# Loading and projecting four blocks of x ahead of the first adjacency tile

## The chip, the cores and the metric

The kernel runs on one NeuronCore of a Trainium2 chip. The metric is the device time of one execution in microseconds, the median of the runs. TensorE (PE) multiplies, ScalarE (ACT) and VectorE (DVE) work on whole tiles element by element, GpSimd (POOL) does small powers and issues some DMAs, SyncE (SP) issues the large loads. Each has its own instruction stream, worked off in order, and they meet by semaphores.

## What is computed

Two graph layers over 8192 nodes with 128 features, each with a residual and a layer norm. `adj` is dense, 8192 x 8192 in fp32 (256 MB).

```python
neigh = adj @ x
h0 = x @ W_self.T + neigh @ W_neigh.T + b          # layer 0
x = _layernorm(x + h0)
A_t = adj + jnp.eye(n)                             # layer 1
D = A_t.sum(axis=1)
D_inv = jnp.where(D > 0, D ** (-0.5), 0)
A_norm = D_inv[:, None] * A_t * D_inv[None, :]
x = _layernorm(x + jax.nn.relu(A_norm @ (x @ W.T + b)))
```

(The two layers of the reference are written into one here, with `W`, `b` of each layer.)

## The kernel before

`adj` is cut into 16 x 16 tiles. A tile is 512 x 512, laid out as 128 partitions of 2048 numbers (8 KB rows, 1 MB). `STEPS` is a fixed list of 392 tile steps, `t` is the place in it: all of row 0 (t = 0 to 15), then row 1 and so on, some tiles used for both layers at once, and at the end tiles that layer 1 still lacks. In row 0 step t is the tile of column t.

fp32 products are made of rounded parts. ScalarE rounds a tile into `a_hi` (`round_tile`, line 277), VectorE subtracts it from the tile for the rest, `a_lo` (`rest_of_tile`, line 431), and TensorE adds into a PSUM bank the products of `a_hi` with the low and high part of the other operand (`high`, line 727, eight matmuls of 512 columns) and of `a_lo` with its high part (`low`, line 733, four). In row 0 the other operand of step t is block t of z = x @ W_neigh.T. There are 16 blocks of 512 nodes. A block of x (`x_t`, 256 KB, 2 KB rows) is loaded by SP into one of four places (`staged`: the tiles `h`, `x1`, `low_own` and the end of `raw`), projected by TensorE into one of four PSUM banks (`project_x`, line 720, recorded as eight matmuls), rounded by ScalarE into `z_hi` (`round_z`, line 264), and VectorE makes `z_lo` (`rest_of_z`, line 390). The semaphore `s_zp` (z_in_psum) counts projected blocks, `s_z` finished ones, `s_hi` rounded tiles, `s_lo` tiles whose rest is made. Tiles land in the four buffers of `raw` in turn; a buffer is loaded again when the rest of its tile is made (line 242).

Nothing but the program's text sets the order on an engine. In row 0 it is:

- SP: W_neigh, block 0, tile 0 in four loads of one quarter each (`s_chunk`, line 246), then for t = 1 to 15 block t and tile t.
- TensorE: six matmuls on zeros (`keep_busy`), block 0, four more on zeros, the high part of tile 0 quarter by quarter, block 1, the low part of tile 0, block 2, and then for t = 1, 2, ... tile t whole (high, wait for its rest, low) and block t+2.
- ScalarE: z of block 0, tile 0 by quarters (`round_first`), z of block 1, and then for t = 1, 2, ... tile t and z of block t+1.
- VectorE: the same order as ScalarE.

GpSimd waits at its start for the third projected block and then loads constants.

Of the kernel before, what the change touches and what calls it, by code (L numbers as in the profile page):

```python
# [12 lines left out]
P = 128  # L13
F = 128
MB = 512
KC = MB // P
NB = 16
SB = 4
TILE = KC * MB
RAW = 4  # L20
STAGED = 4
LAST = F - 1
EPS = 1e-5
TINY = 1.2e-38
# [69 lines left out]
def two_layers(nc, tiles, x_t, w0_t, w1_t, b0, b1, eye, out):  # L94
# [5 lines left out]
    out_v = out.rearrange("(i c p) f -> i p c f", c=KC, p=P)  # L100

    def loads(t):
        return t // RAW + (t % RAW > 0)

    def ended0(t):
        return [row for row in range(NB) if END0[row] == t]
# [14 lines left out]
    with ctx:  # L121
# [6 lines left out]
        def sem(name):  # L128
            return ctx.enter_context(nc.semaphore(name))
# [10 lines left out]
        raw = sb("raw", [P, RAW * TILE + MB])  # L140
# [28 lines left out]
        h_v, x1_v, g_raw = chunked(h[:, :]), chunked(x1[:, :]), chunked(wide[:, :])  # L169
        averager, w1_raw, b1_row = (low_own[:, n * F:(n + 1) * F] for n in range(3))  # L170
        staged = [h[:, :], x1[:, :], low_own[:, :], low_late]
        x1_back = z_hi[:, :, :, :].bitcast(fp32)
        low_back = z_lo[:, :, :, :].bitcast(fp32).rearrange("p j c f -> p j (c f)")
        sum_t = [acc_t, wide]
# [2 lines left out]
        def split(home, more, t):  # L177
            if SLOT[t] < 2:
# [14 lines left out]
        tr_v = chunked(ps_tr[:, :])  # L193

        s_warm = sem("zeros_ready")
        s_chunk = [sem(f"first_tile_chunk{c}_loaded") for c in range(KC)]
        s_hi0 = sem("first_tile_chunks_a_hi_ready")
        s_wnld, s_wn = sem("wn_loaded"), sem("wn_shifted")
        s_const, s_fill = sem("const_loaded"), sem("constants_filled")
        s_w, s_w1fill, s_w1ld, s_mean, s_w1 = (sem(n) for n in ("ws_ready", "w1_room_filled", "w1_loaded",  # L200
                                                                "w1_mean_in_psum", "w1_centred"))
        s_xs = [sem(f"x_staged{n}") for n in range(STAGED)]
        s_zp, s_zh, s_z = sem("z_in_psum"), sem("z_hi_ready"), sem("z_ready")
        s_raw = [sem(f"raw_loaded{n}") for n in range(RAW)]
# [23 lines left out]

        @block.sync
        def _(sp):  # L230
            def load_x(j):
                if j >= STAGED:
                    sp.wait_ge(s_zp, j - STAGED + 1)
                sp.dma_start(staged[j % STAGED], x_t[:, j * MB:(j + 1) * MB]).then_inc(s_xs[j % STAGED], 16)

            sp.dma_start(wn_t[:, :], w0_t[F:2 * F, :]).then_inc(s_wnld, 16)
            load_x(0)
            for t, (_, row, col) in enumerate(STEPS):
                if 0 < t < NB:
                    load_x(t)  # L240
                if t >= RAW:
                    sp.wait_ge(s_lo, t - RAW + 1)
                n = t % RAW
                if t == 0:
                    for c in range(KC):
                        sp.dma_start(raw[:, c * MB:(c + 1) * MB], tiles[0, :, c * MB:(c + 1) * MB]
                                     ).then_inc(s_chunk[c], 16)
                else:
                    sp.dma_start(raw[:, n * TILE:(n + 1) * TILE], tiles[row * NB + col, :, :]).then_inc(s_raw[n], 16)

            half = KC // 2
            for c in (0, half):
                sp.wait_ge(s_yhalf, c // half + 1)
                sp.dma_start(out_v[ROW_AT[-1], :, c:c + half, :], h2[(NB - 1) % RESULTS][:, c:c + half, :]
                             ).then_inc(s_ylast, 16)
            for n in range(RESULTS):
                sp.wait_ge(s_yst[n], 16 * len(range(n, NB - 1, RESULTS)))
            sp.wait_ge(s_ylast, 2 * 16)

        @block.scalar  # L260
        def _(act):
# [17 lines left out]
                                     ACT.Copy).then_inc(s_hi, 1)  # L279

            def round_first():
                for c in range(KC):
                    act.wait_ge(s_chunk[c], 16)
                    done = nc.scalar.activation(a_hi[:, 0, c, :], raw[:, c * MB:(c + 1) * MB], ACT.Copy)
                    done.then_inc(s_hi0 if c < KC - 1 else s_hi, 1)

# [57 lines left out]
                                                bias=shift2[:, n, c:c + 1], scale=rstd2[:, n, c:c + 1])  # L344
                done.then_inc(s_y, 1)

            round_z(0)
            round_first()
            round_z(1)
            for t in range(1, COUNT + 9):  # L350
                if t < COUNT:
                    round_tile(t)
                if t + 1 < NB:
                    round_z(t + 1)
                for row in ended0(t - 2):
                    copy_row(row)
                for row in owned(t - 2):
                    copy_own(row)
                for row in ended0(t - 3):
                    fetch_h(row)  # L360
                for k in ended1(t - 3):
                    if k < NB - 1:
                        relu(k)
                    else:
                        relu_last()
                for row in scaled(t - 1):
                    round_g(row)
                for k in ended1(t - 8):
                    if k < NB - 1:
                        finish(k)  # L370

        @block.vector
        def _(dve):
# [165 lines left out]
                    if c % 2 == 1:  # L539
                        done.then_inc(s_yhalf, 1)  # L540

            rest_of_z(0)
            rest_of_first()
            rest_of_z(1)
            for t in range(1, COUNT + 5):
                if t + 1 in DIAGONAL:
                    add_one(t + 1)
                if t < COUNT:
                    rest_of_tile(t)
                if t + 1 < NB:  # L550
                    rest_of_z(t + 1)
                if t == 6:
                    prepare_self()
                if t == NB + 1:
                    room_for_w1()
                if t == NB + 8:
                    centre_w1()
                for k in ended1(t - 1):
                    if k < NB - 1:
                        add_low(k)  # L560
                for n in grouped(t - 2):
                    copy_late(n)
                for row in ended0(t - 3):
                    measure(row)
                for k in ended1(t - 3):
                    if k < NB - 1:
                        residual(k)
                for k in ended1(t - 4):
                    if k < NB - 1:
                        measure_last(k)  # L570
                for row in scaled(t):
                    scale_g(row)
                for row in scaled(t - 1):
                    rest_of_g(row)
                for row in scaled(t - 2):
                    normalise(row)
                if t == COUNT:
                    last_row()

        @block.gpsimd  # L580
        def _(pool):
            pool.wait_ge(s_zp, 3)
            pool.dma_start(ws_t[:, :], w0_t[0:F, :]).then_inc(s_const, 16)
            pool.dma_start(ident[:, :], eye).then_inc(s_const, 16)
            pool.dma_start(b0_col[:, :], b0).then_inc(s_const, 16)
# [122 lines left out]
        def _(pe):  # L708
# [4 lines left out]
                                     start=True, stop=True)  # L713

            def project_x(j):
                pe.wait_ge(s_xs[j % STAGED], 16 * (j // STAGED + 1))
                if j >= len(ps_z):
                    pe.wait_ge(s_z, j - len(ps_z) + 1)
                for c in range(KC):
                    done = nc.tensor.matmul(ps_z[j % len(ps_z)][:, c, :], staged[j % STAGED][:, c * P:(c + 1) * P],  # L720
                                            wn_t[:, :], start=True, stop=True)
                done.then_inc(s_zp, 1)

# [43 lines left out]
            def first_tile():  # L767
                pe.wait_ge(s_z, 1)
                for c in range(KC):
                    if c < KC - 1:  # L770
                        pe.wait_ge(s_hi0, c + 1)
                    else:
                        pe.wait_ge(s_hi, 1)
                    for part in (z_lo, z_hi):
                        done = nc.tensor.matmul(acc0[:, :], part[:, 0, c, :], a_hi[:, 0, c, :],
                                                start=c == 0 and part is z_lo, stop=False)
                done.then_inc(s_hifree, 1)
                project_x(1)
                pe.wait_ge(s_lo, 1)
                low(acc0, 0, z_hi[:, 0, :, :], False).then_inc(s_lofree, 1)  # L780

# [65 lines left out]
            pe.wait_ge(s_warm, 1)  # L847
            keep_busy(6)
            pe.wait_ge(s_wn, 1)
            project_x(0)  # L850
            keep_busy(4)
            first_tile()
            project_x(2)
            for t in range(1, COUNT + 2):
                if t < COUNT:
                    kind, row, col = STEPS[t]
                    if kind in "FD":
                        layer0_tile(t, row, col, kind == "D")
                    elif kind == "L":
                        late_tile(t, col)  # L860
                    else:
                        last_tile(t, row, col)
                if t + 2 < NB:
                    project_x(t + 2)
                if t == NB + 6:
                    mean_of_w1()
                for row in ended0(t - 1):
                    turn_row(row)
                for k in ended1(t - 1):
                    if k < NB - 1:  # L870
                        project_row(k)
                    else:
                        project_last()
# [27 lines left out]
```

## Time and profile before

| | us |
|---|---|
| median of 3 runs (lowest, highest) | 1476.21 (1475.77, 1476.69) |
| the profiled execution | 1479.34 |
| its span in the profile | 1477.5 |
| TensorE busy in it | 1460.9 (99%) |
| VectorE busy | 1023.0 (69%) |
| ScalarE busy | 833.4 (56%) |

Busy time says how long an engine had an instruction in work. The span is what the trace covers; some 2 us of the execution lie around it. The trace gives, for each instruction, its start and length, the idle time of the engine before it and what ended that. A line number behind an engine is a line of the kernel.

### The profile page before, as it was taken

The numbers are of one execution on the slowest core, as the hardware profiler recorded it, in microseconds if no ns is written. First come the engines' busy times: TensorE is split into PE (matmuls) and PEld (weight loads), VectorE is DVE, ScalarE is ACT, GpSimd is POOL, SyncE is SP. The second block draws the span as 40 slices with busy tenths as digits, with TensorE's granted clock in tenths as the row PEclk, the third lists the DMA queues.
The fourth block names the chain that finished last, engine by engine and source line by source line (L and its number), as shares of the span: only waits on it lengthen the run. The fifth ranks groups of instructions, "written<-read, shape, count | busy, mean of one in ns | idle before, by whom it ended". The sixth has DMA issues, their size and how long they took to land.

```text
span 1477.5 us, 16370 instructions
## 1 busy us (share of the span) xinstructions
PE 1460.9 (99%) x6508; PEld 1197.1 (81%) x6508; DVE 1023.0 (69%) x897; ACT 833.4 (56%) x599; POOL 274.3 (19%) x269
## 2 busy tenths in 40 slices
PE   9999999999999999999999999999999999999996
PEld 7888888888888888788888888888888888888775
DVE  6888778677675866657574666665575556579997
ACT  5766656556463645445453554554554445557985
POOL 0022102022020202002020020010020022134874
PEclk9999999999999999999999999999999999999998
DMA  9999889888787877778686787787787779989995
GB/s 360 359 368 371 338 334 334 318 318 312 294 313 260 329 284 273 301 272 316 228 310 221 266 320 257 268 297 270 256 308 265 261 245 371 389 298 361 340 358 181
DMA packets 71052, 447.77 MB, mean 303 GB/s; under 512 B 8656, under 2 KB 9296, under 8 KB 20928
## 3 DMA queue, kind: packets, MB, share of 16 engines
q1 hardware_dynamic: 59872, 415.59, 76.0%
q0 software_dynamic: 11104, 31.14, 6.9%
q8 instruction: 51, 0.84, 0.2%
q14 instruction: 25, 0.20, 0.0%
HBM read 427.82 MB, written 18.61 MB: 302 GB/s over the span
## 4 chain that ended last, share of the span: by engine, by line
PE 87%; DVE 5%; DMA 4%; issue 2%; ACT 2%; POOL 1%; SPq 0%; DVEq 0%; ACTq 0%; POOLq 0%
PE acc L727 31%; PE acc L733 16%; PE own L727 15%; PE late L727 11%; PE own L733 7%; PE late L733 5%; DMA raw<-tiles 4%; DVE a_lo L431 2%; DVE g_lo L431 1%; ACT a_hi L277 1%; PE acc L741 1%; DVE stats L447 1%; PE ps_tr L749 0%; PE late L720 0%; ACT g_hi L277 0%
## 5 line engine op out<-in xcount | busy, mean ns | idle before, releaser
L431 DVE TENSOR_TENSOR a_lo<-raw,a_hi 128x2048 fp32r<-128x2048 f32 x359 | 821.0, 2289 | 422.6 <-ACT a_hi L277 421.0
L277 ACT ACTIVATE a_hi<-raw 128x2048 fp32r<-128x2048 f32 x359 | 688.2, 1918 | 564.7 <-PE own L727 318.3
L727 PE MATMUL acc<-a_hi,z_lo 128*128 128x512 f32 x1008 | 399.0, 396 | 1.3 <-ACT a_hi L277 1.3
L727 PE MATMUL acc<-a_hi,z_hi 128*128 128x512 f32 x1008 | 392.9, 390 | 0.0
L733 PE MATMUL acc<-a_lo,z_hi 128*128 128x512 f32 x1012 | 272.2, 391 | 0.5 <-DVE a_lo L431 0.5
L733 PEld LDWEIGHTS acc<-a_lo,z_hi 128*128 128x128 f32 x1012 | 189.2, 188 | 42.9 <-DVE a_lo L431 4.0
L727 PEld LDWEIGHTS acc<-a_hi,z_lo 128*128 128x128 f32 x1008 | 189.4, 188 | 42.4 <-issue 2.5
L727 PEld LDWEIGHTS acc<-a_hi,z_hi 128*128 128x128 f32 x1008 | 189.5, 188 | 40.0 <-issue 1.9
L727 PE MATMUL own<-a_hi,g_lo 128*128 128x512 f32 x492 | 191.8, 390 | 0.0
L727 PE MATMUL own<-a_hi,g_hi 128*128 128x512 f32 x492 | 191.5, 389 | 0.0
L727 PE MATMUL late<-a_hi,g_lo 128*128 128x512 f32 x332 | 132.3, 399 | 0.0
L733 PE MATMUL own<-a_lo,g_hi 128*128 128x512 f32 x492 | 132.0, 390 | 0.1
L727 PE MATMUL late<-a_hi,g_hi 128*128 128x512 f32 x332 | 129.4, 390 | 0.0
L733 PEld LDWEIGHTS own<-a_lo,g_hi 128*128 128x128 f32 x492 | 92.2, 188 | 20.3 <-DVE a_lo L431 1.3
L727 PEld LDWEIGHTS own<-a_hi,g_lo 128*128 128x128 f32 x492 | 92.4, 188 | 19.1
L727 PEld LDWEIGHTS own<-a_hi,g_hi 128*128 128x128 f32 x492 | 92.4, 188 | 19.0
L628 POOL DMA_DIRECT2D low_spill<-raw x23 | 20.3, 881 | 436.1 <-DVE raw L485 436.1
L733 PE MATMUL late<-a_lo,g_hi 128*128 128x512 f32 x332 | 88.8, 390 | 0.0
L431 DVE TENSOR_TENSOR g_lo<-raw,g_hi 128x2048 fp32r<-128x2048 f32 x32 | 72.9, 2282 | 5.6 <-ACT g_hi L277 5.6
L277 ACT ACTIVATE g_hi<-raw 128x2048 fp32r<-128x2048 f32 x32 | 61.2, 1916 | 24.9 <-DMA raw<-tiles 15.1
L727 PEld LDWEIGHTS late<-a_hi,g_lo 128*128 128x128 f32 x332 | 62.3, 188 | 14.5 <-issue 1.7
L727 PEld LDWEIGHTS late<-a_hi,g_hi 128*128 128x128 f32 x332 | 62.4, 188 | 14.3 <-issue 1.7
(166 smaller groups left out, 1037.2 us busy)
## 6 DMA issues: line engine op xcount, KB each, us to landing
raw<-tiles SPq DMA_DIRECT2D x391, 1024.0 KB, 6.0
low_spill<-raw POOLq DMA_DIRECT2D x24, 256.0 KB, 6.2
wide<-x_t POOLq DMA_DIRECT2D x16, 256.0 KB, 5.6
x_spill<-x POOLq DMA_DIRECT2D x16, 256.0 KB, 5.0
z_lo<-low_spill POOLq DMA_DIRECT2D x16, 256.0 KB, 8.7
low_spill<-low_own POOLq DMA_DIRECT2D x15, 256.0 KB, 5.9
z_hi<-x_spill POOLq DMA_DIRECT2D x15, 256.0 KB, 7.3
h<-x_t SPq DMA_DIRECT2D x4, 256.0 KB, 9.1
```

What stands on the lines that cost most here:

```text
L277: nc.scalar.activation(a_hi_at[t], raw[:, n * TILE:(n + 1) * TILE].rearrange("p (c m) -> p c m", c=KC), ACT.Copy).then_inc(s_hi, 1)
L431: nc.vector.tensor_tensor(a_lo_at[t], raw[:, n * TILE:(n + 1) * TILE].rearrange("p (c m) -> p c m", c=KC), a_hi_at[t].bitcast(fp32), ALU.s ...
L447: done = nc.vector.bn_stats(stats[:, room, c, :], from_h[:, c, :])
L628: pool.dma_start(low_spill[row, :, :], low_late, accum_op=ALU.add).then_inc(s_latest, 16)
L727: done = nc.tensor.matmul(bank[:, :], part[:, c, :], a_hi_at[t][:, c, :], start=first and c == 0 and part is lo, stop=False)
L733: done = nc.tensor.matmul(bank[:, :], hi[:, c, :], a_lo_at[t][:, c, :], start=False, stop=final and c == KC - 1)
L741: nc.tensor.matmul(acc[row % 2][:, :], ws_t[:, :], wide[:, :], start=False, stop=True).then_inc(s_row, 1)
```

## The change

The first four blocks of x are loaded in two loads (blocks 0 and 1, blocks 2 and 3; 4 KB rows) into the fourth buffer of `raw`, ahead of the first tile, and all four are projected ahead of it. The first tile comes in one load of 8 KB rows; ScalarE and VectorE still work on it by quarters. Blocks 4 to 15 come one by one as before, block t+2 ahead of tile t, for t = 2 to 13. The load of tile 3, whose buffer holds the four blocks, waits for four projected blocks. In the loops over t, TensorE, ScalarE and VectorE each handle block t+3 behind tile t.

```diff
--- before.py
+++ after.py
@@ -19,6 +19,9 @@
 TILE = KC * MB
 RAW = 4
 STAGED = 4
+
+AHEAD = 4
+PAIR = 2
 LAST = F - 1
 EPS = 1e-5
 TINY = 1.2e-38
@@ -100,7 +103,7 @@
     out_v = out.rearrange("(i c p) f -> i p c f", c=KC, p=P)
 
     def loads(t):
-        return t // RAW + (t % RAW > 0)
+        return t // RAW + 1
 
     def ended0(t):
         return [row for row in range(NB) if END0[row] == t]
@@ -169,6 +172,7 @@
         h_v, x1_v, g_raw = chunked(h[:, :]), chunked(x1[:, :]), chunked(wide[:, :])
         averager, w1_raw, b1_row = (low_own[:, n * F:(n + 1) * F] for n in range(3))
         staged = [h[:, :], x1[:, :], low_own[:, :], low_late]
+        ahead = raw[:, (RAW - 1) * TILE:RAW * TILE]
         x1_back = z_hi[:, :, :, :].bitcast(fp32)
         low_back = z_lo[:, :, :, :].bitcast(fp32).rearrange("p j c f -> p j (c f)")
         sum_t = [acc_t, wide]
@@ -193,12 +197,12 @@
         tr_v = chunked(ps_tr[:, :])
 
         s_warm = sem("zeros_ready")
-        s_chunk = [sem(f"first_tile_chunk{c}_loaded") for c in range(KC)]
         s_hi0 = sem("first_tile_chunks_a_hi_ready")
         s_wnld, s_wn = sem("wn_loaded"), sem("wn_shifted")
         s_const, s_fill = sem("const_loaded"), sem("constants_filled")
         s_w, s_w1fill, s_w1ld, s_mean, s_w1 = (sem(n) for n in ("ws_ready", "w1_room_filled", "w1_loaded",
                                                                 "w1_mean_in_psum", "w1_centred"))
+        s_ahead = [sem(f"first_x_pair{n}_loaded") for n in range(AHEAD // PAIR)]
         s_xs = [sem(f"x_staged{n}") for n in range(STAGED)]
         s_zp, s_zh, s_z = sem("z_in_psum"), sem("z_hi_ready"), sem("z_ready")
         s_raw = [sem(f"raw_loaded{n}") for n in range(RAW)]
@@ -228,25 +232,27 @@
 
         @block.sync
         def _(sp):
+            def load_pair(n):
+                at = slice(n * PAIR * MB, (n + 1) * PAIR * MB)
+                sp.dma_start(ahead[:, at], x_t[:, at]).then_inc(s_ahead[n], 16)
+
             def load_x(j):
-                if j >= STAGED:
+                if j >= AHEAD + STAGED:
                     sp.wait_ge(s_zp, j - STAGED + 1)
                 sp.dma_start(staged[j % STAGED], x_t[:, j * MB:(j + 1) * MB]).then_inc(s_xs[j % STAGED], 16)
 
             sp.dma_start(wn_t[:, :], w0_t[F:2 * F, :]).then_inc(s_wnld, 16)
-            load_x(0)
+            for n in range(AHEAD // PAIR):
+                load_pair(n)
             for t, (_, row, col) in enumerate(STEPS):
-                if 0 < t < NB:
-                    load_x(t)
+                if 2 <= t < NB - AHEAD + 2:
+                    load_x(t + AHEAD - 2)
+                if t == RAW - 1:
+                    sp.wait_ge(s_zp, AHEAD)
                 if t >= RAW:
                     sp.wait_ge(s_lo, t - RAW + 1)
                 n = t % RAW
-                if t == 0:
-                    for c in range(KC):
-                        sp.dma_start(raw[:, c * MB:(c + 1) * MB], tiles[0, :, c * MB:(c + 1) * MB]
-                                     ).then_inc(s_chunk[c], 16)
-                else:
-                    sp.dma_start(raw[:, n * TILE:(n + 1) * TILE], tiles[row * NB + col, :, :]).then_inc(s_raw[n], 16)
+                sp.dma_start(raw[:, n * TILE:(n + 1) * TILE], tiles[row * NB + col, :, :]).then_inc(s_raw[n], 16)
 
             half = KC // 2
             for c in (0, half):
@@ -279,8 +285,8 @@
                                      ACT.Copy).then_inc(s_hi, 1)
 
             def round_first():
-                for c in range(KC):
-                    act.wait_ge(s_chunk[c], 16)
+                act.wait_ge(s_raw[0], 16)
+                for c in range(KC):
                     done = nc.scalar.activation(a_hi[:, 0, c, :], raw[:, c * MB:(c + 1) * MB], ACT.Copy)
                     done.then_inc(s_hi0 if c < KC - 1 else s_hi, 1)
 
@@ -344,14 +350,15 @@
                                                 bias=shift2[:, n, c:c + 1], scale=rstd2[:, n, c:c + 1])
                 done.then_inc(s_y, 1)
 
-            round_z(0)
+            for j in range(AHEAD - 1):
+                round_z(j)
             round_first()
-            round_z(1)
+            round_z(AHEAD - 1)
             for t in range(1, COUNT + 9):
                 if t < COUNT:
                     round_tile(t)
-                if t + 1 < NB:
-                    round_z(t + 1)
+                if t + AHEAD - 1 < NB:
+                    round_z(t + AHEAD - 1)
                 for row in ended0(t - 2):
                     copy_row(row)
                 for row in owned(t - 2):
@@ -539,16 +546,17 @@
                     if c % 2 == 1:
                         done.then_inc(s_yhalf, 1)
 
-            rest_of_z(0)
+            for j in range(AHEAD - 1):
+                rest_of_z(j)
             rest_of_first()
-            rest_of_z(1)
+            rest_of_z(AHEAD - 1)
             for t in range(1, COUNT + 5):
                 if t + 1 in DIAGONAL:
                     add_one(t + 1)
                 if t < COUNT:
                     rest_of_tile(t)
-                if t + 1 < NB:
-                    rest_of_z(t + 1)
+                if t + AHEAD - 1 < NB:
+                    rest_of_z(t + AHEAD - 1)
                 if t == 6:
                     prepare_self()
                 if t == NB + 1:
@@ -579,7 +587,7 @@
 
         @block.gpsimd
         def _(pool):
-            pool.wait_ge(s_zp, 3)
+            pool.wait_ge(s_zp, AHEAD + 2)
             pool.dma_start(ws_t[:, :], w0_t[0:F, :]).then_inc(s_const, 16)
             pool.dma_start(ident[:, :], eye).then_inc(s_const, 16)
             pool.dma_start(b0_col[:, :], b0).then_inc(s_const, 16)
@@ -713,11 +721,16 @@
                                      start=True, stop=True)
 
             def project_x(j):
-                pe.wait_ge(s_xs[j % STAGED], 16 * (j // STAGED + 1))
+                if j < AHEAD:
+                    pe.wait_ge(s_ahead[j // PAIR], 16)
+                    block = ahead[:, j * MB:(j + 1) * MB]
+                else:
+                    pe.wait_ge(s_xs[j % STAGED], 16 * (j // STAGED))
+                    block = staged[j % STAGED]
                 if j >= len(ps_z):
                     pe.wait_ge(s_z, j - len(ps_z) + 1)
                 for c in range(KC):
-                    done = nc.tensor.matmul(ps_z[j % len(ps_z)][:, c, :], staged[j % STAGED][:, c * P:(c + 1) * P],
+                    done = nc.tensor.matmul(ps_z[j % len(ps_z)][:, c, :], block[:, c * P:(c + 1) * P],
                                             wn_t[:, :], start=True, stop=True)
                 done.then_inc(s_zp, 1)
 
@@ -775,7 +788,6 @@
                         done = nc.tensor.matmul(acc0[:, :], part[:, 0, c, :], a_hi[:, 0, c, :],
                                                 start=c == 0 and part is z_lo, stop=False)
                 done.then_inc(s_hifree, 1)
-                project_x(1)
                 pe.wait_ge(s_lo, 1)
                 low(acc0, 0, z_hi[:, 0, :, :], False).then_inc(s_lofree, 1)
 
@@ -847,10 +859,10 @@
             pe.wait_ge(s_warm, 1)
             keep_busy(6)
             pe.wait_ge(s_wn, 1)
-            project_x(0)
-            keep_busy(4)
+            for j in range(AHEAD):
+                project_x(j)
+            keep_busy(2)
             first_tile()
-            project_x(2)
             for t in range(1, COUNT + 2):
                 if t < COUNT:
                     kind, row, col = STEPS[t]
@@ -860,8 +872,8 @@
                         late_tile(t, col)
                     else:
                         last_tile(t, row, col)
-                if t + 2 < NB:
-                    project_x(t + 2)
+                if t + AHEAD - 1 < NB:
+                    project_x(t + AHEAD - 1)
                 if t == NB + 6:
                     mean_of_w1()
                 for row in ended0(t - 1):
```

ScalarE around tiles 1 to 3 in the kernel before (the banks late0, late1, ps_tr and own hold blocks 0, 1, 2, 3, then 4, 5 and so on; a_hi<-raw of 128x2048 is a whole tile):

```order
L264 ACTIVATE z_hi<-late1 128x4x127 [waits z_in_psum]
L277 ACTIVATE a_hi<-raw 128x2048 [waits raw_loaded1]
L264 ACTIVATE z_hi<-ps_tr 128x4x127 [waits z_in_psum]
L277 ACTIVATE a_hi<-raw 128x2048 [waits a_lo_ready,a_hi_multiplied,raw_loaded2]
L264 ACTIVATE z_hi<-own 128x4x127 [waits z_in_psum]
L277 ACTIVATE a_hi<-raw 128x2048 [waits a_lo_ready,a_hi_multiplied,raw_loaded3]
```

and in the changed kernel:

```order
L270 ACTIVATE z_hi<-own 128x4x127 [waits z_in_psum]
L283 ACTIVATE a_hi<-raw 128x2048 [waits raw_loaded1]
L270 ACTIVATE z_hi<-late0 128x4x127 [waits z_in_psum]
L283 ACTIVATE a_hi<-raw 128x2048 [waits a_lo_ready,a_hi_multiplied,raw_loaded2]
L270 ACTIVATE z_hi<-late1 128x4x127 [waits z_in_psum]
L283 ACTIVATE a_hi<-raw 128x2048 [waits a_lo_ready,a_hi_multiplied,raw_loaded3]
```

Between tiles 1 and 2 stood block 2 and now stands block 4; between tiles 2 and 3 stood block 3 and now stands block 5.

TensorE before, from the low part of tile 0 to the block behind tile 1 (L733 low parts, L727 high parts, L720 projections):

```order
L733 MATMUL acc0<-a_lo,z_hi 128x512 [waits a_lo_ready]
L733 MATMUL acc0<-a_lo,z_hi 128x512 x3
L720 MATMUL ps_tr<-wn_t,low_own 128x128 [waits x_staged2]
L720 MATMUL ps_tr<-wn_t,low_own 128x128 x3
L727 MATMUL acc0<-a_hi,z_lo 128x512 [waits a_hi_ready,z_ready]
...
L733 MATMUL acc0<-a_lo,z_hi 128x512 [waits a_lo_ready]
L733 MATMUL acc0<-a_lo,z_hi 128x512 x3
L720 MATMUL own<-wn_t,raw 128x128 [waits x_staged3]
L720 MATMUL own<-wn_t,raw 128x128 x3
```

and in the changed kernel (L746 low parts, L740 high parts, L733 projections):

```order
L746 MATMUL acc0<-a_lo,z_hi 128x512 [waits a_lo_ready]
L746 MATMUL acc0<-a_lo,z_hi 128x512 x3
L740 MATMUL acc0<-a_hi,z_lo 128x512 [waits a_hi_ready,z_ready]
...
L746 MATMUL acc0<-a_lo,z_hi 128x512 [waits a_lo_ready]
L746 MATMUL acc0<-a_lo,z_hi 128x512 x3
L733 MATMUL late0<-wn_t,h 128x128 [waits z_ready,x_staged0]
L733 MATMUL late0<-wn_t,h 128x128 x3
```

Behind the low part of tile 0 stood block 2 and now stands nothing; behind that of tile 1 stood block 3 and now stands block 4. Blocks 0 to 3 have moved ahead of tile 0.

## Rows read from the trace of the kernel before

**Rows 1.** The page, busy time of each engine (us, share, instructions)

```profile
PE 1460.9 (99%) x6508; PEld 1197.1 (81%) x6508; DVE 1023.0 (69%) x897; ACT 833.4 (56%) x599; POOL 274.3 (19%) x269
```

**Rows 2.** Chain of waits by time, 12 to 23 us (start, length, piece)

```profile
4.03 8.40 DMA raw<-tiles
...
12.45 1.92 ACT a_hi L277
...
14.40 2.30 DVE a_lo L431
...
16.74 1.21 PE acc L733 x4
17.96 0.89 PE own L720 x8
18.85 1.85 PE acc L727 x8
20.70 0.92 PE acc L733 x4
21.61 0.89 PE late L720 x8
```

**Rows 3.** The same view from 60 to 70 us

```profile
60.91 0.91 PE acc L733 x4
61.81 0.91 PE own L720 x8
...
67.52 1.20 PE acc L733 x4
```

**Rows 4.** Timeline, ScalarE, 12.3 to 19.6 us (start, length, instruction, idle before)

```profile
12.45 1.91 ACT L277 ACTIVATE a_hi<-raw 128x2048 fp32r<-128x2048 f32 x1 [0.21 <-DMA raw<-tiles]
...
15.62 1.92 ACT L277 ACTIVATE a_hi<-raw 128x2048 fp32r<-128x2048 f32 x1 [0.69 <-DMA raw<-tiles]
18.88 0.60 ACT L264 ACTIVATE z_hi<-own 128x508 fp32r<-128x508 f32 x1 [1.35 <-PE own L720]
19.38 1.91 ACT L277 ACTIVATE a_hi<-raw 128x2048 fp32r<-128x2048 f32 x1
```

**Rows 5.** Windows: from:to, sum, busy by engine, clock, DMA share, GB/s

```profile
5.00:10.00 5.00, 4.47 (x17) 2.73 (x15) 2.60 (x5) 3.01 (x5) 0.00 (x0) 1.00 0.98 327
10.00:15.00 5.00, 4.18 (x25) 3.38 (x25) 1.95 (x4) 3.06 (x3) 0.40 (x1) 1.00 1.02 421
...
20.00:60.00 40.00, 40.00 (x221) 34.29 (x220) 32.46 (x29) 26.51 (x23) 0.00 (x0) 1.00 1.00 391
```

**Rows 6.** Timeline of the start: first projection, last three quarters of tile 0

```profile
4.18 1.91 PE L720 MATMUL late<-wn_t,h 128*128 128x128 f32 x8
...
8.02 1.92 ACT L284 ACTIVATE a_hi<-raw 128x512 fp32r<-128x512 f32 x3 [0.78 <-DMA raw<-tiles]
```

**Rows 7.** Timeline, TensorE, and windows around its longest idle time

```profile
1450.08 0.39 PE L727 MATMUL acc<-g_hi,g_lo 128*128 128x512 f32 x1
1450.32 0.39 PE L727 MATMUL acc<-g_hi 128*128 128x512 f32 x1
1452.66 1.20 PE L733 MATMUL acc<-g_lo,g_hi 128*128 128x512 f32 x4 [1.96 <-DVE g_lo L431]
...
1454.58 0.63 PE L727 MATMUL acc<-a_hi,g_hi 128*128 128x512 f32 x1
1455.00 0.63 PE L727 MATMUL acc<-a_hi,g_lo 128*128 128x512 f32 x1
...
1454.15:1457.57 3.42, 3.42 (x10) 2.64 (x9) 3.38 (x11) 3.39 (x6) 0.27 (x1) 0.50 0.76 295
1457.57:1461.00 3.43, 3.43 (x20) 2.96 (x19) 3.43 (x2) 1.87 (x5) 3.43 (x2) 1.00 0.02 10
```

## The prediction

> **What bounds the kernel now.** First the page's busy times [rows 1]: TensorE is busy 99% of the span, so nearly every microsecond that its stream loses anywhere is lost at the end, and the question is only where it starves. Then the chain of waits in order of time. Up to 16.74 us the chain runs over the load of tile 1 (issued 4.03, landed 12.43), its rounding by ScalarE and the rest by VectorE; from 16.74 on it is TensorE alone, piece after piece [rows 2], up to 62.7 us [rows 3]. In that stretch each tile of row 0 costs TensorE its high part, its low part and one projection of a block of x, 1.85 + 0.92 + 0.89 = 3.66 us [rows 2]; from the low part of tile 1 (16.74) to that of tile 13 (60.91) it is 44.17 us, or 3.68 us a tile [rows 2, 3]. TensorE is busy 40.00 of 40.00 us from 20 to 60 [rows 5].
>
> Why it can be so dense is seen in ScalarE's stream [rows 4]. The rounding of tile 1 starts at 12.45, of tile 2 at 15.62, of tile 3 at 19.38. The rounding of a projected block stands between two tiles, and the block it needs was projected one tile earlier: the z_hi at 18.88 (block 3) stands behind the rounding of tile 2 and asks only for TensorE's work up to tile 1. ScalarE is one tile ahead of TensorE, so its 1.35 us of waiting there cost nothing.
>
> **The start.** Before, tile 1 stood behind x block 0, tile 0 and block 1. After, it stands behind blocks 0 to 3 and tile 0, so 0.52 MB more; at the 421 GB/s of the stretch from 10 to 15 us [rows 5] that is 1.25 us. Against it stand the larger rows. The stretch from 5 to 10 us, with 2 KB rows, moved 327 GB/s at a full DMA share, that from 10 to 15, mostly 8 KB rows, 421 [rows 5]. If all of that difference is due to the rows, the 1.57 MB of tile 0 and the first two blocks save 4.8 - 3.7 = 1.1 us; if it is due to the start itself, nothing. So tile 1 lands 0.15 to 1.25 us later, at 12.6 to 13.7, and tile 0, a tile's 2.5 us ahead of it, at 10.1 to 11.2. I take 10.6.
>
> From there ScalarE rounds four quarters (0.64 us each, 1.92 for three [rows 6]), then block 3 (0.60), then tile 1 (1.91), and VectorE needs 2.30 for the rest [rows 2, 4]. The low part of tile 1 can start 2.56 + 0.60 + 1.91 + 2.30 + 0.07 = 7.44 us after tile 0 landed: 18.0 (17.5 to 18.6) against 16.74. TensorE has then one projection more behind it (0.89) than before. By itself this would be +1.3 - 0.9 = +0.4 us, between -0.1 and +1.0.
>
> By the Trainium skill, DMA: Bandwidth & Descriptors, Rules for kernel authors, small transfers are to be made one large one, which speaks for this part of the change; the trace's 327 against 421 GB/s agrees in sign, and it is the upper end of the saving above.
>
> **The moved projections.** This is the large term. In the order of the changed kernel TensorE projects block t+3 behind tile t's low part, where it projected block t+2 before. ScalarE and VectorE, however, now take block t+3 right behind the rounding of tile t, where they took block t+1. The distance between making a block and asking for it was one tile and is now none. So ScalarE, in front of the rounding of tile t+1, waits for z_in_psum t+4, which comes only when TensorE has finished tile t whole. Queued behind that wait is the rounding of tile t+1, and VectorE and TensorE wait for that.
>
> The length of this loop can be read off the trace, because block 3 before was in just that position to tile 1: rounding of tile 1 at 12.45, its rest at 14.40, low part at 16.74, projection of block 3 at 17.96 [rows 2], z_hi at 18.88, next tile's rounding at 19.38 [rows 4]. That is 6.93 us from one rounding to the next, with nothing in it that could overlap. It holds for t = 1 to 12 (blocks 4 to 15), twelve times. From 18.0 the low part of tile 13 then starts at 18.0 + 12 x 6.93 = 101.2, where it was 60.91. From there to the low part of tile 15 before takes 6.61 us [rows 3]; after, block 15 is already projected and TensorE has 0.92 + 1.85 + 0.92 + 1.85 = 5.5 us of work, with VectorE's 2.30 a tile below it: -1.1. Sum at full clock: +1.3 + (83.2 - 44.2) - 1.1 = **+39.2 us**. Nothing gives it back, since TensorE has no idle time to fill in later rows [rows 1].
>
> The loads have slack in this: 1.31 MB per 6.93 us is 189 GB/s, less than half of what rows 5 show. SP's new wait ahead of tile 3's load (four blocks projected, about 9 us) and GpSimd's wait for six blocks, which comes to stand behind tile 2 (about 27 us), hold only loads wanted tens of microseconds later. The two keep-busy matmuls fewer are cover for a wait for data and cost nothing if the wait is longer than they are.
>
> **The clock.** TensorE now works 1.85 + 0.92 + 0.89 = 3.66 us of 6.93 and idles some 2.6 us in one piece. The trace has one such place: an idle time of 1.96 us ahead of 1452.66, after which the granted clock reads 0.50 (1.2 GHz) for 3.42 us from 1454.15, and 512-column matmuls start 0.43 us apart instead of 0.23 [rows 7]. A stretch like that does 1.7 us less work. If it lies over low part and projection it costs the loop all of it; over the high part, which at half clock ends 1.97 + 3.4 = 5.4 us after the rounding began where VectorE is done at 4.3, it costs 1.1 us. If the clock stays at half throughout, the loop grows by 1.1 + 0.9 + 1.0 = 3.0 us (the projection took 1.91 us at the cold start and 0.89 later [rows 6, 2]). So the term is between 0 and 12 x 3.0 = 36 us. I take one low stretch in most rounds, 1.25 us a round on average, **+15 us**, since the idle piece is longer than the one that brought the clock down, while the busy half may hold or restore it in some rounds.
>
> By the Trainium skill, TensorE: Matmul & The Clock Gate, HAM oscillation, a loop of short matmul bursts and waits starts each burst at the low clock; rows 7 agree for a single gap. By that rule alone every round's burst would begin at half clock and the time would be near the upper rival below.
>
> **Sum.** +39.2 + 15 = +54 us. The profiled execution took 1479.34 us (span 1477.5), which gives 1533.5 for such a one; it lay 3.1 us above the median of the runs, 1476.21, and on that the change comes to **1530 us**.
>
> **The rivals.** (a) The loop, with the clock held at full throughout: 1476.2 + 39 = 1515. For it: 3.66 us of dense work in each round, and the clock reads 1.00 from 5 to 15 us, where TensorE was idle for 1.35 us in all [rows 5]; against it rows 7. (b) The loop with the clock at half throughout: 1515 + 36 = 1551. Against it: at 1457.57, after one dense stretch, the clock was back [rows 7]. (c) The loop in part only: if ScalarE got some rounds ahead, the price falls by 3.3 us a round. Nothing in the order does that. (d) On the other side: ScalarE isn't held, because a block is always in PSUM when asked for. Then only the start is left, 1476.2 + 0.4 = 1476.6 (1475.2 to 1477.2), no change or slightly faster. It decides at whether TensorE projects block t+3 before it has to wait for tile t's rest; the listing puts it behind, so this would need my reading of the semaphore's count to be wrong.
>
> **How the numbers follow.** The loop with a clock that falls in part of the rounds 0.52 (1518 to 1546, likeliest 1530), clock full 0.26 (1513 to 1518), clock at half 0.12 (1546 to 1555), loop in part 0.05 (1480 to 1512), not held 0.05 (1475 to 1477.5). The range from 1513 to 1550 leaves out the last two and half of the third, some 0.16. A change of under 0.2% (3 us) can hardly be measured here, and counts as the same. Faster by more 0.02, within 0.03, slower 0.95.
>
> **What would show it.** Right: from about 18 to 100 us TensorE's busy share falls to about half; ScalarE's longest waits are z_hi for a projection, some 4 to 5 us twelve times; the roundings in row 0 lie 6.9 us apart or more; the granted clock reads 0.50 in some windows there; low part of tile 15 starts near 107 us plus the clock's share. Wrong: roundings 3.7 us apart in row 0, or a clock that never leaves 1.00, or a loss that stands anywhere behind row 0.

## The result and the profile after

| | before | after |
|---|---|---|
| median (lowest, highest), us | 1476.45 (1475.77, 1479.53), 4 runs | 1519.49 (1518.13, 1519.83), 4 runs |
| profiled execution, us | 1479.34 | 1519.51 |
| its span, us | 1477.5 | 1517.7 |

The changed kernel is 43.0 us slower, ratio 1.0287 (95% interval 1.0274 to 1.0301). The page's busy times of the changed kernel, against [rows 1]:

```profile
PE 1470.5 (97%) x6506; PEld 1199.6 (79%) x6506; DVE 1023.6 (67%) x897; ACT 833.0 (55%) x599; POOL 277.8 (18%) x269
```

TensorE is busy 9.6 us longer with the same matmuls but for two on zeros, and idle for 47 us of the span where it was 17. The page's slices of TensorE's busy time, before and after, show where: each digit is a slice of some 38 us in tenths, and the loss is in the first three.

```profile
PE   9999999999999999999999999999999999999996
PE   7679999999999999999999999999999999999997
```

The chain of waits of the changed kernel in order of time, against [rows 2]. The first held round and an ordinary one behind it:

```profile
15.10 2.30 DVE a_lo L438
...
17.45 1.19 PE acc L746 x4
18.64 0.91 PE late L733 x8
...
20.06 1.91 ACT a_hi L283
...
42.88 1.91 ACT a_hi L283
...
44.81 2.30 DVE a_lo L438
...
47.16 1.20 PE acc L746 x4
48.36 0.91 PE late L733 x8
49.26 0.02 issue
49.28 0.04 ACT z_hi L270
49.33 0.45 issue
49.77 1.91 ACT a_hi L283
...
104.75 1.20 PE acc L746 x4
...
110.49 0.91 PE acc L746 x4
```

Where before the chain was TensorE alone, it now goes round all three engines: rounding 1.91, rest 2.30, low part 1.20, projection 0.91, and 0.5 us until the next rounding starts, 6.89 us from 42.88 to 49.77. The low part of tile 13 starts at 104.75 and that of tile 15 at 110.49, where it was 67.52 [rows 3]: +43.0 us. So at the end of row 0 the whole difference of the medians, 43.0 us, is there, and there is no sign that rows 1 to 15 and the last steps add anything. The spans of the two traces differ by 40.2 us only, since the profiled execution before lay 2.9 us above its median: from the low part of tile 15 to the end it took 1410.0 us, the changed one 1407.2, and the profiled executions of all kernels here lie between 1406 and 1412.

ScalarE's timeline in the changed kernel, against [rows 4]: in front of each z_hi it waits 4.5 us and more for TensorE, where it waited 1.35.

```profile
13.15 1.91 ACT L283 ACTIVATE a_hi<-raw 128x2048 fp32r<-128x2048 f32 x1
19.57 0.59 ACT L270 ACTIVATE z_hi<-late 128x508 fp32r<-128x508 f32 x1 [4.50 <-PE late L733]
20.06 1.90 ACT L283 ACTIVATE a_hi<-raw 128x2048 fp32r<-128x2048 f32 x1
27.61 0.59 ACT L270 ACTIVATE z_hi<-late 128x508 fp32r<-128x508 f32 x1 [5.64 <-PE late L733]
28.10 1.90 ACT L283 ACTIVATE a_hi<-raw 128x2048 fp32r<-128x2048 f32 x1
35.49 0.59 ACT L270 ACTIVATE z_hi<-ps_tr 128x508 fp32r<-128x508 f32 x1 [5.50 <-PE ps_tr L733]
```

There are twelve such waits. Eight rounds take 6.9 us. Four are longer (the roundings lie at 20.06, 28.10, 35.98, and later at 84.31, 92.43, 100.47: 8.04, 7.88, 8.12 and 8.04 us). The windows of the changed kernel tell why (sum; busy us of TensorE's matmuls, its weight loads, VectorE, ScalarE and GpSimd; granted clock, DMA share, GB/s):

```profile
22.99:26.40 3.41, 3.41 (x10) 2.64 (x9) 1.30 (x1) 0.00 (x0) 0.00 (x0) 0.50 0.43 151
26.40:29.82 3.42, 1.17 (x9) 0.94 (x8) 0.69 (x1) 2.21 (x2) 1.94 (x4) 1.00 0.90 341
29.82:33.23 3.41, 3.08 (x7) 2.51 (x8) 2.29 (x1) 0.18 (x1) 0.91 (x2) 0.50 0.28 98
33.23:87.84 54.61, 32.86 (x161) 25.07 (x160) 24.16 (x23) 19.14 (x16) 0.00 (x0) 1.00 0.51 183
...
94.67:98.08 3.41, 3.41 (x9) 2.63 (x9) 1.98 (x1) 0.00 (x0) 0.00 (x0) 0.50 0.15 19
```

In the long rounds the granted clock stands at 0.50 (1.2 GHz) for 3.4 us (a fourth such stretch is that from 87.84 to 91.26). From 33.2 to 87.8 us it stays at 1.00, though TensorE idles 2.6 us in every round there and is busy only 32.86 of 54.61 us.

### The profile page after: what moved, and what is told of

Read it like the earlier page. It is cut to its first block, busy times and chain, and to the rows that moved or that the text cites. A ratio compares the mean times of both kernels' runs of the same rounds, so it can differ in the third digit from the quotient of the medians.

```text
span 1517.7 us, 16361 instructions
## 1 busy us (share of the span) xinstructions
PE 1470.5 (97%) x6506; PEld 1199.6 (79%) x6506; DVE 1023.6 (67%) x897; ACT 833.0 (55%) x599; POOL 277.8 (18%) x269
## 4 chain that ended last, share of the span: by engine, by line
PE 85%; DVE 7%; ACT 3%; DMA 3%; issue 2%; POOL 0%; DVEq 0%; SPq 0%; ACTq 0%
PE acc L740 29%; PE acc L746 16%; PE own L740 15%; PE late L740 10%; PE own L746 7%; PE late L746 5%; DVE a_lo L438 4%; ACT a_hi L283 3%; DMA raw<-tiles 2%; DVE g_lo L438 1%; PE acc L754 1%; PE late L733 1%; DVE stats L454 1%; PE ps_tr L762 0%; PE ps_tr L733 0%
## 5 line engine op out<-in xcount | busy, mean ns | idle before, releaser
L740 PE MATMUL acc<-a_hi,z_lo 128*128 128x512 f32 x1008 | 400.8, 398 | 31.0 <-ACT a_hi L283 30.9
L740 PE MATMUL acc<-a_hi,z_hi 128*128 128x512 f32 x1008 | 395.2, 392 | 0.0
L746 PE MATMUL acc<-a_lo,z_hi 128*128 128x512 f32 x1012 | 274.9, 394 | 2.8 <-DVE a_lo L438 2.2
L740 PEld LDWEIGHTS acc<-a_hi,z_lo 128*128 128x128 f32 x1008 | 190.3, 189 | 74.4 <-issue 35.3
L746 PEld LDWEIGHTS acc<-a_lo,z_hi 128*128 128x128 f32 x1012 | 189.6, 189 | 49.5 <-DVE a_lo L438 9.8
L740 PEld LDWEIGHTS acc<-a_hi,z_hi 128*128 128x128 f32 x1008 | 190.7, 189 | 40.8 <-issue 1.9
L740 PE MATMUL own<-a_hi,g_lo 128*128 128x512 f32 x492 | 191.6, 389 | 0.0
L740 PE MATMUL own<-a_hi,g_hi 128*128 128x512 f32 x492 | 191.4, 389 | 0.0
L740 PE MATMUL late<-a_hi,g_lo 128*128 128x512 f32 x332 | 132.2, 398 | 0.0
L746 PE MATMUL own<-a_lo,g_hi 128*128 128x512 f32 x492 | 131.8, 390 | 0.2
L740 PE MATMUL late<-a_hi,g_hi 128*128 128x512 f32 x332 | 129.3, 389 | 0.0
L746 PEld LDWEIGHTS own<-a_lo,g_hi 128*128 128x128 f32 x492 | 92.1, 188 | 20.2 <-DVE a_lo L438 1.2
L740 PEld LDWEIGHTS own<-a_hi,g_hi 128*128 128x128 f32 x492 | 92.4, 188 | 19.1
L740 PEld LDWEIGHTS own<-a_hi,g_lo 128*128 128x128 f32 x492 | 92.3, 188 | 19.1
L746 PE MATMUL late<-a_lo,g_hi 128*128 128x512 f32 x332 | 88.8, 389 | 0.0
L740 PEld LDWEIGHTS late<-a_hi,g_hi 128*128 128x128 f32 x332 | 62.3, 188 | 14.4 <-issue 1.7
L740 PEld LDWEIGHTS late<-a_hi,g_lo 128*128 128x128 f32 x332 | 62.3, 188 | 14.5 <-issue 1.7
```

Source lines behind the costliest of these rows:

```text
L740: done = nc.tensor.matmul(bank[:, :], part[:, c, :], a_hi_at[t][:, c, :], start=first and c == 0 and part is lo, stop=False)
L746: done = nc.tensor.matmul(bank[:, :], hi[:, c, :], a_lo_at[t][:, c, :], start=False, stop=final and c == KC - 1)
```

## Experiments

**1. One block ahead again, TensorE's side.** All the new loads stay.

```diff
             keep_busy(2)
             first_tile()
+            project_x(AHEAD)
...
-                if t + AHEAD - 1 < NB:
-                    project_x(t + AHEAD - 1)
+                if t + AHEAD < NB:
+                    project_x(t + AHEAD)
```

> The changed kernel with all its loads and the same work, but TensorE projects block t+4 behind tile t (block 4 behind tile 0) where it projected block t+3, so that ScalarE again asks for a block one tile after it was made. Theory (the whole loss is that TensorE makes a block exactly when ScalarE asks for it): roundings in row 0 lie 3.6 to 3.7 us apart, no clock fall, time 1475.5 us (1474.5 to 1477). Rival (the new loads or the first tile in one load carry a part): the time stays 3 us or more above 1476.5, with waits for raw or x in the first 20 us.

Measured: 1475.54 us against 1475.92 before on the same chip, ratio 0.9999 (0.9989 to 1.0009). The 43 us are gone, and only the distance between making and asking for a block was changed, back to one tile. ScalarE's timeline of this kernel has the short waits again, and roundings 3.6 to 3.7 us apart:

```profile
19.25 0.60 ACT L270 ACTIVATE z_hi<-late 128x508 fp32r<-128x508 f32 x1 [1.27 <-PE late L733]
19.75 1.91 ACT L283 ACTIVATE a_hi<-raw 128x2048 fp32r<-128x2048 f32 x1
...
23.39 1.91 ACT L283 ACTIVATE a_hi<-raw 128x2048 fp32r<-128x2048 f32 x1
```

**2. The same from the other side.** TensorE's stream stays as changed; ScalarE and VectorE take each block one tile later. The edit is the same in both engines' code; ScalarE's:

```diff
-            for j in range(AHEAD - 1):
+            for j in range(AHEAD - 2):
                 round_z(j)
             round_first()
-            round_z(AHEAD - 1)
+            round_z(AHEAD - 2)
...
-                if t + AHEAD - 1 < NB:
-                    round_z(t + AHEAD - 1)
+                if t + AHEAD - 2 < NB:
+                    round_z(t + AHEAD - 2)
```

> The changed kernel with TensorE's stream as it is, but ScalarE and VectorE take block t+2 behind tile t where they took block t+3 (and block 2 behind the first tile). The distance of one tile comes back from the other side. Theory: roundings in row 0 3.6 to 3.7 us apart, 1475.5 us (1474 to 1477). Rival (it is TensorE's changed stream, not the pairing of both, that costs): 1500 or more.

Measured: 1475.22 us against 1476.5 before on the same chip, ratio 0.9993 (0.9983 to 1.0002). ScalarE's timeline:

```profile
22.10 0.60 ACT L270 ACTIVATE z_hi<-late 128x508 fp32r<-128x508 f32 x1 [1.24 <-PE late L733]
22.59 1.91 ACT L283 ACTIVATE a_hi<-raw 128x2048 fp32r<-128x2048 f32 x1
```

The next rounding starts at 26.22, 3.6 us later. Neither stream costs anything by itself; only the pair of them does. This kernel has the lowest median of all kernels here, but its interval holds 1, so it isn't shown to be faster than the kernel before.

**3. The fault put into the kernel before**, whose loads stay old.

```diff
             first_tile()
-            project_x(2)
...
-                if t + 2 < NB:
-                    project_x(t + 2)
+                if t + 1 < NB:
+                    project_x(t + 1)
```

> The kernel before with its old loads, but TensorE projects block t+1 behind tile t where it projected t+2. The distance from making to asking is none, as in the changed kernel, for t = 1 to 14. Theory: 14 rounds of 6.9 us instead of 3.7, +45 us, and 1.1 us more for each round in which the clock falls: 1522 to 1530. Rival (the loads make the loss): 1476 to 1480.

Measured: 1524.97 us against 1475.92 before, ratio 1.0329 (1.0315 to 1.0343), +49.1 us. In the trace the low part of tile 15 starts at 115.63, 48.1 us later than before. Fourteen held rounds of 6.9 us where there were 3.63 make 45.8 us of it, and 2.3 us are the clock, which fell twice near the end of the row; the last microsecond up to the measured 49.1 is within the interval. ScalarE's timeline:

```profile
18.64 0.59 ACT L264 ACTIVATE z_hi<-ps_tr 128x508 fp32r<-128x508 f32 x1 [4.52 <-PE ps_tr L720]
19.13 1.90 ACT L277 ACTIVATE a_hi<-raw 128x2048 fp32r<-128x2048 f32 x1
...
26.03 1.90 ACT L277 ACTIVATE a_hi<-raw 128x2048 fp32r<-128x2048 f32 x1
```

The same 4.5 us of waiting and the same 6.90 us round stand in a kernel without any of the new loads.

**4. Half the rounds held.**

```diff
-                if t + AHEAD - 1 < NB:
+                if t == 6:
                     project_x(t + AHEAD - 1)
+                ahead_by = AHEAD if t >= 6 else AHEAD - 1
+                if t + ahead_by < NB:
+                    project_x(t + ahead_by)
```

> The changed kernel, held for tiles 1 to 6; behind tile 6 TensorE projects two blocks and stays one block ahead from then on. Theory (the loss is so much per held round, 3.2 us, and no round behind them repeats it): 6 x 3.2 = 19 us and 0 to 3 us for the clock: 1494 to 1499. Rival (a loss once for all, or one that holds on): near 1476 or near 1519.

Measured: 1496.5 us against 1475.92 of before, ratio 1.0135 (1.0121 to 1.0149), +20.6 us. Six held rounds, in two of which the clock fell, give about half of the loss of twelve. The change of pace is in ScalarE's timeline:

```profile
50.13 1.90 ACT L283 ACTIVATE a_hi<-raw 128x2048 fp32r<-128x2048 f32 x1
56.54 0.59 ACT L270 ACTIVATE z_hi<-late 128x508 fp32r<-128x508 f32 x1 [4.50 <-PE late L733]
57.03 1.90 ACT L283 ACTIVATE a_hi<-raw 128x2048 fp32r<-128x2048 f32 x1
58.83 0.59 ACT L270 ACTIVATE z_hi<-ps_tr 128x508 fp32r<-128x508 f32 x1
...
67.13 0.59 ACT L270 ACTIVATE z_hi<-late 128x508 fp32r<-128x508 f32 x1 [1.26 <-PE late L733]
67.62 1.91 ACT L283 ACTIVATE a_hi<-raw 128x2048 fp32r<-128x2048 f32 x1
```

**5. The clock's share.** Eight matmuls on zeros behind each projection of the changed kernel's loop.

```diff
                 if t + AHEAD - 1 < NB:
                     project_x(t + AHEAD - 1)
+                    keep_busy(8)
```

> The changed kernel with eight matmuls on zeros into the unused bank acc1 behind each projection of row 0 (1.8 us in an idle time of 2.6 us). Theory (idle time brings the clock down in four of twelve rounds, 1.1 us each): granted clock 1.00 throughout row 0, all rounds 6.9 us, 1519.5 - 4.5 = 1515 us. Rival (the four long rounds have another cause, or the filler stands in the way of the next high part): 1519 or more.

Measured: 1514.80 us, ratio to before 1.025 (1.0235 to 1.0265), 4.7 us below the changed kernel's 1519.49; the two ran on different chips, and taken against the kernel before on each (1475.92 and 1476.45) it is 38.9 against 43.0, so 4.1 us. TensorE's timeline, the window of 20 to 100 us, and ScalarE's roundings of tiles 1 and 13 in this kernel:

```profile
19.75 2.09 PE L720 MATMUL acc<-g_hi 128*128 128x512 f32 x8
22.58 0.47 PE L740 MATMUL acc<-a_hi,z_lo 128*128 128x512 f32 x1 [0.73 <-ACT a_hi L283]
...
20.00:100.00 80.00, 69.42 (x323) 51.84 (x323) 36.10 (x31) 30.40 (x25) 2.83 (x5) 1.00 0.52 193
...
13.62 1.91 ACT L283 ACTIVATE a_hi<-raw 128x2048 fp32r<-128x2048 f32 x1
...
96.45 3.70 ACT L283 ACTIVATE a_hi<-raw 128x2048 fp32r<-128x2048 f32 x2
```

The filler fits in front of the next high part, the clock reads 1.00 from 20 to 100 us and every round takes 6.9 us. The twelve rounds take 82.8 us (13.62 to 96.45) where they took 87.3 (13.15 to 100.47). So the clock's share was some 4.5 us, and it came from TensorE's idle time. The five runs of this kernel lie between 1511.35 and 1514.87 us, so the times alone give this share no better than to a few microseconds; the traces give it more closely.

**6 to 8. The loads.** The last question was what the new loads do by themselves. Run 6 is the kernel before with the first tile in one load:

```diff
-                if t == 0:
-                    for c in range(KC):
-                        sp.dma_start(raw[:, c * MB:(c + 1) * MB], tiles[0, :, c * MB:(c + 1) * MB]
-                                     ).then_inc(s_chunk[c], 16)
-                else:
-                    sp.dma_start(raw[:, n * TILE:(n + 1) * TILE], tiles[row * NB + col, :, :]).then_inc(s_raw[n], 16)
+                sp.dma_start(raw[:, n * TILE:(n + 1) * TILE], tiles[row * NB + col, :, :]).then_inc(s_raw[n], 16)
```

> The kernel before with the first tile in one load of 8 KB rows, nothing else changed. Theory A (2 KB rows and many loads slow the first 10 us, 327 GB/s against 428 in the changed kernel): tile 0 lands near 7 us, tile 1 near 10 instead of 12.4, low part of tile 1 near 14.5 instead of 16.7, 1474.5 us. Theory B (the slowness belongs to the start, whatever the rows): tile 1 near 12.4 and 1476.

Run 7 is run 1 with the first tile in four loads again (the same edit the other way round), run 8 is run 1 with the first four blocks of x in four loads:

```diff
-PAIR = 2
+PAIR = 1
```

> As the run that is one block ahead, but the first tile again in four loads of 2 KB rows. Theory A: its last quarter lands 1 to 2 us later than the 8.8 us of the whole load, tile 1 near 12.5 to 13; the low part of tile 1 up to 1 us later; time within 1 us of 1475.5. Theory B: tile 1 lands at 11.3 as with the whole load.

> As the run that is one block ahead, but the first four blocks in four loads of 2 KB rows instead of two of 4 KB rows. Block 0 lands earlier (3.8 us instead of 5.0), so TensorE has less idle time before it. Theory A: tile 1 lands 0.2 to 0.6 us later than 11.3; time within 1 us of 1475.5. Theory B (the pairs made the start quick): tile 1 lands at 12.5 or later.

Measured, with tile 1's landing as its issue plus the time to landing, and the GB/s of the window from 5 to 10 us:

| | median us | ratio to before | tile 1 lands | 5 to 10 us |
|---|---|---|---|---|
| before | 1476.5 | | 12.4 | 327 |
| run 6, before with tile 0 whole | 1476.72 | 1.0000 (0.9990 to 1.0011) | 10.5 | 402 |
| run 1, pairs and tile 0 whole | 1475.54 | 0.9999 (0.9989 to 1.0009) | 11.1 | 428 |
| run 7, pairs, tile 0 in quarters | 1477.35 | 0.9998 (0.9987 to 1.0010) | 13.4 | 295 |
| run 8, single blocks, tile 0 whole | 1475.75 | 0.9999 (0.9986 to 1.0013) | 13.2 | 350 |

(Run 1 was on another chip, with 1475.92 for before.) The windows from 5 to 15 us of run 7, with 2 KB rows for tile 0:

```profile
5.00:10.00 5.00, 4.90 (x23) 4.93 (x24) 1.17 (x2) 1.19 (x2) 0.00 (x0) 1.00 0.96 295
10.00:15.00 5.00, 4.71 (x24) 3.77 (x24) 3.89 (x7) 4.40 (x7) 0.00 (x0) 1.00 1.02 424
```

and of run 1:

```profile
5.00:10.00 5.00, 5.00 (x29) 5.00 (x30) 1.29 (x2) 1.50 (x3) 0.00 (x0) 1.00 1.03 428
10.00:15.00 5.00, 4.69 (x24) 3.14 (x24) 4.10 (x8) 4.64 (x7) 0.00 (x0) 1.00 1.01 410
```

Fewer and larger loads in the start bring tile 1 in some 2 us earlier, whichever of the two is made larger: 12.4 against 10.5 (tile 0 in the kernel before), 13.4 against 11.1 (tile 0, run 7 against run 1), 13.2 against 11.1 (the blocks, run 8 against run 1). In run 8 the rival came true, theory B: the pairs matter as much as the whole tile. How much of it is the length of the rows isn't shown, since the number of loads changes with it: with fewer loads ahead of it tile 1 is also issued earlier, at 2.6 us instead of 4.03 in run 6.

Theory A holds for run 6 in tile 1's landing (10.5, expected near 10), but not behind it: the low part of tile 1 starts at 15.96, where 14.5 was expected and 16.74 was measured before, and the time is no shorter. ScalarE's timeline of run 6 shows where the gain goes:

```profile
11.19 0.59 ACT L258 ACTIVATE z_hi<-late 128x508 fp32r<-128x508 f32 x1 [1.71 <-PE late L714]
11.68 1.90 ACT L271 ACTIVATE a_hi<-raw 128x2048 fp32r<-128x2048 f32 x1
...
22.67 1.92 ACT L271 ACTIVATE a_hi<-raw 128x2048 fp32r<-128x2048 f32 x1 [0.33 <-DMA raw<-tiles]
...
27.72 1.92 ACT L271 ACTIVATE a_hi<-raw 128x2048 fp32r<-128x2048 f32 x1 [0.66 <-DMA raw<-tiles]
```

Tile 1 lies there from 10.5 us, but ScalarE first has to take block 1, which TensorE projects only behind the high part of tile 0. So the rounding of tile 1 starts only 0.8 us earlier than before, and later roundings wait for their loads; the load of the tile rounded at 27.72 was issued at 15.93 and took 11.8 us. TensorE, freed early, meets a supply of tiles that isn't ahead yet. Row 1 starts there at 70.0 us, before at 69.6. In runs 1 and 2, where the changed loads stand with the distance of one tile, the low part of tile 15 starts at 66.8 and 66.5 us, before at 67.52: the change as it was meant gains 0.8 to 1.0 us in the trace, too little to be seen in the time.

## Why the prediction was right, and where it was off

**The moved projections** were the cause. Predicted: twelve rounds of 6.93 us instead of 3.68. The trace shows twelve, of 6.90 us where the clock is full. Runs 1 and 2 take the loss away from either side, run 3 makes it in the old kernel, run 4 halves it.

**The exit**, predicted at -1.1 us: from the low part of tile 13 to that of tile 15 it is 5.74 us, before 6.61, so -0.9.

**The clock** was mis-sized: +15 us against some 4.5 (four long rounds, 1.1 + 1.0 + 1.2 + 1.1 us above 6.90; run 5 gives 4.1 to 4.7). The mechanism was there, and the price of a fall over the high part, 1.1 us, was near what the falls cost, 1.0 to 1.2; the one from 87.84 on, which lies over the low part and the projection, cost 1.2 too and not the 1.7 priced for it. What was wrong is how often it falls. The 15 us of the sum would have needed nine falls at its dearest price, 1.7 us, and more than twelve at 1.1; there were four. The step that failed is "one low stretch in most rounds, since the idle piece is longer than the one that brought the clock down" [rows 7]. The trace has eight rounds of twelve with 2.6 us idle and the clock at 1.00. One gap followed by a fall doesn't say that each such gap is followed by one. The prediction drew here on the Trainium skill, TensorE: Matmul & The Clock Gate, HAM oscillation, where every burst begins at the low clock. The loop described there has bursts shorter than the waits between them, a condition that the prediction left out; here TensorE was busy 32.86 of 54.61 us, 4.2 us of a round, with one idle piece of 2.6 us. In this loop the measurement decides against the rule as the prediction put it: no fall in 54.6 us. The forecast of 1530 lay 10.5 us too high by this term; the rival with the clock at full, 1515, lay 4.5 too low, by the falls that there were.

**The start** came out near, but from two sizes that were off and cancelled. Tile 0 was to land at 10.1 to 11.2 us and landed at 8.8; tile 1 at 12.6 to 13.7 and landed at 11.3. The saving by larger rows was bounded at 1.1 us from the rates of [rows 5]; tile 1 landed 1.1 us earlier than before with 0.52 MB (1.25 us) more ahead of it, so it was some 2.4. Against it stood what the sum left out, the slow first projections ahead of tile 0: the first two took 3.75 us together, 1.9 each, where one takes 0.91 later. TensorE's and ScalarE's timelines of the changed kernel:

```profile
5.16 3.75 PE L733 MATMUL late<-wn_t,raw 128*128 128x128 f32 x16 [0.77 <-DMA raw<-x_t]
8.71 1.36 PE L733 MATMUL ps_tr<-wn_t,raw 128*128 128x128 f32 x8
10.10 0.60 ACT L270 ACTIVATE z_hi<-ps_tr 128x508 fp32r<-128x508 f32 x1 [0.56 <-PE ps_tr L733]
10.60 2.19 ACT L290 ACTIVATE a_hi<-raw 128x512 fp32r<-128x512 f32 x4
```

ScalarE has three blocks to round before tile 0, and the third isn't projected until 10.1 us, 1.3 us after tile 0 landed. So the low part of tile 1 started at 17.45, predicted 18.0. [Rows 6] had the price, 1.91 us for a projection at the cold start, and it was used for the clock's bound but not here. (The granted clock reads 1.00 over these first projections, before and after, so the prediction's reading of 1.00 from 5 us on, for the rival with the clock at full, says little of its first microseconds.)

**The waits priced at nothing** cost nothing: the load of tile 3 and GpSimd's constants (held until 27.4 us, predicted 27) kept nobody waiting.

**The sum.** 17.45 instead of 16.74 is +0.7; twelve rounds, 87.3 instead of 44.2, are +43.1, of which 4.5 the clock; the exit -0.9. Together +43.0, which is the difference of the medians; that it agrees to a tenth is luck, as the executions of one kernel scatter by more. Forecast: +1.3, +39.0 and +15, -1.1.

## What to carry to other kernels

When engines work through fixed streams, a look-ahead written into one stream has to be moved in all of them by the same count: what matters for each hand-over is the distance between where a thing is made and where it is asked for, and at distance zero the engines run one after another although each has the same work. This can be read from the order before a run: find the producer's place and the consumer's place of the same block, and if the consumer has the next tile's work queued behind it, price a round by the sum of the engines' pieces. And a quicker start is worth only what the later supply lets the stream keep: run 6 had its tile 1 landed 1.9 us earlier and no time gained.

## What the runs showed that was not expected

- The clock stayed at 1.00 for 54.6 us in which TensorE was busy 60% of the time with 2.6 us idle in a piece, yet fell four times in similar rounds of the same execution. The other three timed runs of the changed kernel had a mean granted clock of 0.994 to 0.995 against 0.993 of this one, which would fit a fall more or less from run to run; no trace of them was kept. In the trace the falls came in rounds with the same idle piece of 2.6 us as the others. What decides it was not settled.
- From 5 to 10 us the kernels with tile 0 or the first four blocks in 2 KB rows move 295 to 350 GB/s (402 in run 6, where tile 0 is whole and the blocks are single), those with 4 and 8 KB rows alone 424 to 428. From 10 to 15 us run 7 moves 424, too. Whether it is the length of the rows or the number of loads in the start wasn't told apart.
- Executions of the kernels at 1476 us scatter over 1473 to 1481 us, so that differences in the start of about 1 us, which the traces show, can't be seen in the time.
